# A decoder layer on one core: ternary weights turned in 32 bits, the batch loop reordered, part of the causal mask on GpSimd, the last chunk stored by tiles

## The chip, the cores and the metric

The kernel runs on one core of a Trainium2 chip. The metric is device microseconds of one launch. TensorE multiplies, VectorE (DVE) and ScalarE (ACT) read PSUM and work elementwise, GpSimd (POOL) works elementwise on SBUF and issues DMAs of its own queue, SyncE (SP) issues the other DMAs.

## The reference, cut to what matters

One decoder layer on x (8 batches x 256 positions x 512 channels). The change touches the first sublayer and the output of the last.

```
def act_quant(x):    s = 127 / max(|x|) per row;      return clip(round(x*s), -128, 127) / s
def weight_quant(w): s = 1 / mean(|w|);               return clip(round(w*s), -1, 1) / s
def bitlinear(x, w): return act_quant(x) @ weight_quant(w).T
qkv = bitlinear(x, w_qkv)                              # 16 heads of 32
attn = where(tril, q @ k.T * 32**-0.5, -9e15)
out = softmax(attn) @ v
x = layernorm(x + bitlinear(out, w_proj))
x = layernorm(x + long_convolution(ctx, ctx, x))       # not touched
x = layernorm(x + routed_experts(x) + shared_expert(x))  # 8 experts, 2 per row; only its output is touched
```

## The kernel before, in words

Each engine has a program written out by hand; semaphores order them, and each queue runs strictly in its order. Stage A is the attention, stage B the convolution, stage C the experts.

Stage A, start: SP loads the weights in pieces of four tiles (1 MB) and *x* in two pieces. VectorE sums the weights (weight_sums, L510), scales and rounds them to -1, 0, 1 in three operations per piece of four tiles (ternary, L523 to L525), writing bf16. TensorE turns two tiles at a time (turn_weights, L705), ScalarE copies them to wT (weights_out). qkv turns the quantized inputs (L717), multiplies queries and keys (L733), then values (L740). VectorE scales queries and keys (scale_qk, L562), ScalarE writes their high parts (high_in, L410), GpSimd the low parts (low_parts, L338), and 14 DMAs of SP (stack, L267 and L270), six of GpSimd (stack_low, L347 and L349) and four copies of ScalarE (copy_piece, L424) stack high and low parts of each head under one another, so that one product gives a precise score. A memset by GpSimd puts a row of ones under the stacked keys of each of two buffers (L363, L368).

Each batch b runs through eight pairs of heads. Scores of a pair (scores): two bf16 products put the mask -1e30 on the diagonal blocks of each head in PSUM (L795, L796), two products add the scores (L800, L801). ScalarE takes the exponential (L458), TensorE multiplies with the values (L813, L814), ScalarE copies the result out (L443), TensorE turns it (turn_values, L824), ScalarE copies rows (L449), VectorE normalises them (attention_rows, L613, L617). In the second half of the batch TensorE computes the scores of batch b+1 a first time, head by head with rows and columns exchanged (scores_for_max, L759 to L762), and VectorE takes their maxima (row_max, L570); L574 joins the maxima, TensorE turns them (turn_max, L770), ScalarE negates them (max_columns, L436) and SP puts them as one more row under the stacked queries (L274). At the end of batch b stand qkv of batch b+2 and quantize_rows of the result (L624 to L632). Batch b+1 turns that result (turn_rows, L778), projects it (project, L785), adds *x* (residual, L582) and normalises it; the power -1/2 in it is GpSimd's (rstd_guess, L353). GpSimd also reverses the context of stage B (reverse, L360) in batches 6 and 7.

Stage C ends with two passes of the shared expert for each of four chunks of 256 rows. Beside them GpSimd fetches the routed results, VectorE adds them with their weights (weighted, L1871 and L1876), takes mean and variance (statistics), GpSimd the power, VectorE scale and shift (scales, L1918 to L1926), and ScalarE normalises and SP stores a chunk (finish_rows). The last chunk goes through finish_last after the last products.

Of the kernel before, what the change touches and what calls it, by code (L numbers as in the profile page):

```python
# [18 lines left out]
P = 128  # L19
# [5 lines left out]
def build(nc, A):  # L25
# [8 lines left out]
    PAIRS = H // 2  # L34
    WT = 3 * C // P
# [25 lines left out]
    with ExitStack() as ctx:  # L61
# [29 lines left out]
        mask_s = sb("mask_s", [P, P], BF16)  # L91
        xq_t = sb("xq_t", [P, TB, C])
# [19 lines left out]
        pt = sb("pt", [P, 2, 2, N + P])  # L112
# [5 lines left out]
        aq = sb("aq", [P, TB, C], BF16)  # L118
        aT = sb("aT", [P, KC, N], BF16)
# [12 lines left out]
        krow = nc.dram_tensor("krow", (HK, KP), F32, kind="Internal").ap()  # L132
        where[0] = cin_at
        cin = sb("cin", [P, NT + 1, C])
        wraw_at = where[0]
        wraw = sb("wraw", [P, WALL, C])
        wtern = sb("wtern", [P, WALL, C], BF16)
# [48 lines left out]
        exp_done = sem("exp_done")  # L186
        pv_done = sem("pv_done")
# [23 lines left out]
        def turn_bank(i):  # L211
            return i if i < WT // 2 else 4 + i - WT // 2

# [9 lines left out]
        def low_done(eng, b):  # L223

            for half in range(2):
                eng.wait_ge(s_low[b % 2][half], stacked(b, LOW[half]))

# [17 lines left out]
        def _(sp):  # L245
            sp.dma_start(wraw[:, 0:WCH, :], wqkv_v[:, 0:WCH, :]).then_inc(s_w[0], 16)
            sp.dma_start(xs[:, 0:2 * TB, :], x_tok[:, 0:2 * TB, :]).then_inc(s_x[0], 16)
            for i in range(1, WT // WCH):
                sp.dma_start(wraw[:, i * WCH:(i + 1) * WCH, :], wqkv_v[:, i * WCH:(i + 1) * WCH, :]).then_inc(s_w[i], 16)
            sp.dma_start(wraw[:, WT:WALL, :], wproj_v).then_inc(s_w[WT // WCH], 16)  # L250
            sp.dma_start(xs[:, 2 * TB:NT, :], x_tok[:, 2 * TB:NT, :]).then_inc(s_x[1], 16)
# [3 lines left out]
            def stack(b, e):  # L255
# [3 lines left out]
                if b == 1:  # L259
                    sp.wait_ge(s_wT, WALL // 2)  # L260
# [25 lines left out]
            ahead(1, 1)  # L286
# [3 lines left out]
            for b in range(2, B - 2):  # L290
                ahead(b, b % 2)
                at = each * (b - 2)
                stack_done(sp, b + 2)
                low_done(sp, b + 2)
                sp.dma_start(cin[:, at + 1:at + 1 + each, :], ctx_tok[:, at:at + each, :]).then_inc(s_cin, 16)
            ahead(B - 2, 0)
# [7 lines left out]
        def _(pool):  # L304
# [6 lines left out]
            nc.gpsimd.memset(cx[:], 0.0).then_inc(s_const, 1)  # L311
            nc.gpsimd.memset(mhalf[:], -0.5).then_inc(s_const, 1)
# [28 lines left out]
            def stack_low(b, e):  # L341

                for j in range(HG):
                    rows = slice(DH * j, DH * (j + 1))
                    if j == 0:
                        pool.wait_ge(lo_ready, OG // 2 * (b + 1))
                    nc.gpsimd.dma_start(out=stack_rows(kst, e, 2, j), in_=real[rows, NG:2 * NG, :]).then_inc(s_low[e][j // 2], 16)  # L347
                    if j >= 2:
                        nc.gpsimd.dma_start(out=stack_rows(qst, e, 1, j), in_=real[rows, 0:NG, :]).then_inc(s_low[e][j // 2], 16)  # L349
# [13 lines left out]
            nc.gpsimd.memset(kst[0][KS:KS + 1].bitcast(F32), 1.0).then_inc(ones_row, 1)  # L363
            pool.wait_ge(ones_row, 1)
            low_parts(0)
            stack_low(0, 0)
            pool.wait_ge(s_wT, WALL // 2)
            nc.gpsimd.memset(kst[1][KS:KS + 1].bitcast(F32), 1.0).then_inc(ones_row, 1)  # L368
            pool.wait_ge(ones_row, 2)
            low_parts(1)  # L370
            stack_low(1, 1)

            def batch(b, e):
                if not (isinstance(b, int) and b == 0):
                    rstd_guess(b - 1)
                if not (isinstance(b, int) and b + 2 >= B):
                    low_parts(b + 2)
                    pool.wait_ge(st_ps, PAIRS * (b + 1))
                    stack_low(b + 2, e)
                elif b == B - 2:  # L380
                    pool.wait_ge(s_cin, 16 * (B - 4))
                    reverse(range(0, 10))
                else:
                    reverse(range(10, NT))
# [5 lines left out]
        def _(act):  # L390

            def weights_out(i):
                act.wait_ge(s_wT_ps, i + 1)
                nc.scalar.activation(wT[:, :, 2 * i * P:(2 * i + 2) * P].rearrange("p k (t o) -> p t k o", o=P),
                                     bankbf(turn_bank(i))[:, 0:2 * KC * P].rearrange("p (t k o) -> p t k o", t=2, k=KC),
                                     ACT.Copy).then_inc(s_wT, 1)

            def columns_in(b):
                act.wait_ge(xT_ps, b + 1)
                nc.scalar.activation(xqT[:].rearrange("p k (t n) -> p t k n", n=P),  # L400
                                     bankbf(6).rearrange("p (t k n) -> p t k n", t=TB, k=KC), ACT.Copy).then_inc(xT_sb, 1)
                act.wait_ge(r_ps, b + 1)
                nc.scalar.activation(rs[:], psum[:, 7, 0:N], ACT.Copy).then_inc(r_sb, 1)
# [8 lines left out]
            def values_in(b, e):  # L412
                for t in range(TB):
                    act.wait_ge(v_ps, TB * b + t + 1)
                    nc.scalar.activation(vx[e][:, t, 0:H * VW].rearrange("p (h v) -> p h v", v=VW)[:, :, 0:DH], psum[:, 6 + t, :].rearrange("p (h d) -> p h d", d=DH),
                                         ACT.Copy, scale=vinv[e][:, t:t + 1]).then_inc(v_sb, 1)
# [34 lines left out]
            def softmax(b, e):  # L451
                for p in range(PAIRS):
                    n = PAIRS * b + p
                    act.wait_ge(st_ps, n + 1)
                    if not (isinstance(b, int) and n < 2):
                        act.wait_ge(pv_done, n - 1)
                    s = 2 * (p % 2)
                    nc.scalar.activation(pt[:, p % 2], psum[:, s:s + 2, 0:N + P], ACT.Exp, scale=SCALE).then_inc(exp_done, 1)  # L458
                    if p:
                        values_out(b, p - 1)  # L460
                    if p < 4 and b < B - 1:
                        copy_piece(b + 1, 1 - e, p)
                    if p >= 3 and p % 2:
                        rows_out(b, (p - 3) // 2)
                    if p == 2 and not (isinstance(b, int) and b == 0):
                        attn_columns(b - 1)
                values_out(b, PAIRS - 1)
                rows_out(b, NG - 1)

            def batch(b, e):  # L470
                softmax(b, e)
                if not (isinstance(b, int) and b == B - 1):
                    max_columns(b + 1)
                if not (isinstance(b, int) and b + 2 >= B):
                    columns_in(b + 2)
                    high_in(b + 2)
                    values_in(b + 2, e)

            for i in range(WT // 2):
                weights_out(i)  # L480
            columns_in(0)
            high_in(0)
            values_in(0, 0)
            copy_piece(0, 0, 0)
            copy_piece(0, 0, 1)
            columns_in(1)
            copy_piece(0, 0, 2)
            copy_piece(0, 0, 3)
            values_in(1, 1)
            for i in range(WT // 2, WALL // 2):  # L490
                weights_out(i)
            max_columns(0)
            high_in(1)
# [5 lines left out]
        def _(dve):  # L499
# [8 lines left out]
            def weight_sums(i):  # L508
                dve.wait_ge(s_w[i], 16)
                return nc.vector.tensor_reduce(wsum[:, i * WCH:(i + 1) * WCH], wraw[:, i * WCH:(i + 1) * WCH, :], X, ALU.add,  # L510
# [1665 lines left out]
```

## Time and profile before

| what | us |
|---|---|
| median of 3 runs (lowest, highest) | 1063.37 (1062.89, 1067.82) |
| profiled execution | 1061.71 |
| its span | 1059.8 |
| L574 of batches 0 to 7 in it | 70.67, 98.34, 131.04, 163.73, 196.42, 229.11, 261.81, 294.50 |
| first product of stage B | 338.11 |
| end of the last product of TensorE | 1046.0 |
| busy: TensorE, VectorE, ScalarE, GpSimd | 943.3, 759.3, 465.6, 312.4 |

Times are from one execution by the hardware profiler. A busy share is an average over stages with different limits. "[1.02 <-PE psum L733]" at a row's end is idle time of the engine before it and what ended it. "x4" merges four instructions; the time is that from the first start to the last end.

### The profile page before, as it was taken

What the parts mean: (1) busy time and instruction counts of PE and PEld (TensorE: products, weight loads), DVE (VectorE), ACT (ScalarE), POOL (GpSimd) and SP (SyncE); (2) the same over time, 40 slices, a digit from 0 to 9 for tenths busy, and PEclk for the clock granted to TensorE, in tenths of its full rate; (3) what the DMA queues carried; (4) which work ended last, traced back from release to release, by engine and by line L of the source; (5) the groups of instructions that cost most, each with busy time, mean ns of one, the idle gap of its engine ahead of it and who ended that gap; (6) DMA issues with size and microseconds to landing.
All of it is one profiled execution on the core that took longest, in us unless ns stands there. A gap on an engine that the chain in (4) does not pass through costs nothing.

```text
span 1059.8 us, 18908 instructions
## 1 busy us (share of the span) xinstructions
PE 943.3 (89%) x6636; PEld 818.7 (77%) x6652; DVE 759.3 (72%) x1511; ACT 465.6 (44%) x747; POOL 312.4 (29%) x469
## 2 busy tenths in 40 slices
PE   0679999998984999999578989999999999999994
PEld 0567777777763877777467989999999999999994
DVE  6675887878655699999897552577667667665666
ACT  1525676656651300000255212466566666662332
POOL 2431233311331477777442056000000000005332
PEclk9959999999996999999789999999999999999998
DMA  8323444335501143434400055477888788845333
GB/s 319 75 58 69 103 101 101 90 92 140 140 1 44 50 128 110 129 112 128 140 28 1 2 208 203 150 244 244 290 264 281 257 261 279 248 161 167 120 120 119
DMA packets 80577, 153.17 MB, mean 145 GB/s; under 512 B 7576, under 2 KB 35352, under 8 KB 80512
## 3 DMA queue, kind: packets, MB, share of 16 engines
q1 hardware_dynamic: 73088, 129.23, 39.6%
q0 software_dynamic: 7424, 23.08, 7.3%
q8 instruction: 41, 0.67, 0.3%
q14 instruction: 24, 0.20, 0.1%
HBM read 98.06 MB, written 33.11 MB: 124 GB/s over the span
## 4 chain that ended last, share of the span: by engine, by line
PE 36%; DVE 8%; POOL 3%; issue 2%; ACT 1%; DMA 1%; POOLq 0%; ACTq 0%
PE psum L2068 19%; PE psum L2101 11%; POOL xg L1502 3%; PE psum L2079 3%; PE psum L1995 2%; DVE hl L1829 1%; DVE stats L1687 1%; DVE xs L1681 1%; DVE xl L1818 1%; PE psum L1987 1%; DVE n L1699 0%; DVE hr L1827 0%; ACT hh L1575 0%; DVE got L1871 0%; ACT xh L1544 0%
## 5 line engine op out<-in xcount | busy, mean ns | idle before, releaser
L1138 PE MATMUL psum<-kv,toep 128*128 128x288 f32 x640 | 155.4, 406 | 0.8 <-ACT cT L1036 0.8
L1138 PEld LDWEIGHTS psum<-kv,toep 128*128 128x128 f32 x640 | 121.6, 190 | 34.5 <-ACT cT L1036 1.0
L1511 POOL DMA_INDIRECT got<-yg,slot_i x32 | 32.6, 1018 | 343.4 <-DMA yg<-yout 301.8
L2068 PE MATMUL psum<-xh,wh_g 128*128 128x256 f32 (+1 forms) x384 | 111.1, 289 | 3.5 <-issue 3.5
L1575 ACT ACTIVATE hh<-hr 128x256 fp32r<-128x256 f32 (+1 forms) x96 | 40.2, 418 | 157.8 <-DVE hr L1827 157.8
L2068 PE MATMUL psum<-xl,wh_u 128*128 128x256 f32 (+1 forms) x384 | 108.7, 283 | 0.0
L2068 PE MATMUL psum<-xh,wh_u 128*128 128x256 f32 (+1 forms) x384 | 108.4, 282 | 0.0
L2068 PE MATMUL psum<-xl,wh_g 128*128 128x256 f32 (+1 forms) x384 | 108.3, 282 | 0.0
L2068 PE MATMUL psum<-xh,wl_u 128*128 128x256 f32 (+1 forms) x384 | 108.2, 282 | 0.0
L2068 PE MATMUL psum<-xh,wl_g 128*128 128x256 f32 (+1 forms) x384 | 107.8, 281 | 0.0
L2101 PE MATMUL psum<-wh_d,hh 128*128 128x512 f32 (+1 forms) x213 | 83.9, 394 | 0.0
L2101 PE MATMUL psum<-wh_d,hl 128*128 128x512 f32 (+1 forms) x213 | 83.8, 393 | 0.0
L2101 PE MATMUL psum<-wl_d,hh 128*128 128x512 f32 (+1 forms) x213 | 83.0, 390 | 0.0
L1829 DVE TENSOR_TENSOR hl<-hr,hh 128x256 fp32r<-128x256 f32 (+1 forms) x96 | 48.8, 508 | 47.5 <-ACT hh L1575 47.5
L570 DVE TENSOR_REDUCE cx<-psum 128x3 f32<-128x384 f32 x128 | 66.2, 554 | 22.3 <-PE psum L762 20.4
L2068 PEld LDWEIGHTS psum<-xh,wh_g 128*128 128x128 f32 (+1 forms) x384 | 69.1, 180 | 5.2 <-issue 4.2
L1043 ACT ACTIVATE kv<-cT 128x256 f32 (+1 forms) x32 | 13.2, 416 | 134.5 <-PE psum L1138 134.4
L2068 PEld LDWEIGHTS psum<-xh,wl_u 128*128 128x128 f32 (+1 forms) x384 | 69.8, 182 | 0.0
L2068 PEld LDWEIGHTS psum<-xl,wh_g 128*128 128x128 f32 (+1 forms) x384 | 69.1, 180 | 0.8
L458 ACT ACTIVATE pt<-psum 128x768 f32<-128x768 f32 x64 | 51.5, 805 | 40.9 <-PE psum L801 40.1
L2068 PEld LDWEIGHTS psum<-xh,wl_g 128*128 128x128 f32 (+1 forms) x384 | 69.5, 181 | 0.0
L2068 PEld LDWEIGHTS psum<-xh,wh_u 128*128 128x128 f32 (+1 forms) x384 | 69.5, 181 | 0.0
(303 smaller groups left out, 2518.5 us busy)
## 6 DMA issues: line engine op xcount, KB each, us to landing
stg_g<-in_wg SPq DMA_DIRECT2D x23, 704.0 KB, 5.5
stg_u<-in_wu SPq DMA_DIRECT2D x23, 704.0 KB, 5.8
stg_d<-in_wd SPq DMA_DIRECT2D x23, 512.0 KB, 4.2
xg<-zero SPq DMA_DIRECT2D x32, 312.0 KB, 3.7
toep<-krow SPq DMA_DIRECT2D x32, 256.0 KB, 3.4
xrow<-xg SPq DMA_DIRECT2D x16, 512.0 KB, 4.9
yg<-yout SPq DMA_DIRECT2D x16, 512.0 KB, 5.7
qst<-hi SPq DMA_DIRECT2D x48, 128.0 KB, 2.4
```

Source lines behind the costliest of these rows:

```text
L458: nc.scalar.activation(pt[:, p % 2], psum[:, s:s + 2, 0:N + P], ACT.Exp, scale=SCALE).then_inc(exp_done, 1)
L570: ins = nc.vector.tensor_reduce(cx[:, :, h], psum[:, 7 - h % 2, 0:N + P].rearrange("p (a n) -> p a n", n=P), X, ALU.max)
L1043: nc.scalar.activation(kv[e][:, :, DIAG:PAIRN], a[:, :, ds(I * h, I)], ACT.Square).then_inc(kv_sq, 1)
L1138: ins = mm(psum[:, 4 * e + lb, :].rearrange("p (b n) -> p b n", n=YROW)[:, :, 0:PAIRN], toep[e][:, d], kv[e][:, mb * B:(mb + 1) * B, :], s ...
L1502: nc.gpsimd.indirect_dma_start(out=xg_rows, out_offset=bass.IndirectOffsetOnAxis(slot_i[:, w, t:t + 1], 0), in_=xs[:, t, :], in_offset=Non ...
L1511: nc.gpsimd.indirect_dma_start(out=got[i % 2][:, t, w, :], out_offset=None, in_=yg_rows, in_offset=bass.IndirectOffsetOnAxis(slot_i[:, w, ...
L1575: nc.scalar.activation(hh[j.e][0:w, f, :], hr[0:w, f, :], ACT.Copy).then_inc(hh_ready, 1)
L1829: tt(hl[j.e][0:w, f, :], hr[0:w, f, :], hh[j.e][0:w, f, :].bitcast(F32), ALU.subtract).then_inc(hl_ready, 1)
L1995: ins = nc.tensor.transpose(psum[:, TR + t, k * P:(k + 1) * P], xrow[r.e][:, t, k * P:(k + 1) * P], ident[:])
L2068: ins = mm(psum[0:w, f, i * J:(i + 1) * J], ww[j.wp][i][:, k, f0:f0 + w], xx[j.xe][:, k, :], start=(k == 0 and ww is wh and xx is xh), sto ...
L2079: ins = mm(psum[:, i, 0:F], xx[j.xe][:, k, 0:P], ww[j.wp][i][:, k, :], start=(k == 0 and ww is wh and xx is xh), stop=(k == KC - 1 and ww ...
L2101: ins = mm(psum[:, DN + t, :], aa[j.e][0:w, f, t * P:(t + 1) * P], ww[j.wp][2][0:w, f, :], start=(f == 0 and aa is hh and ww is wh and (al ...
```

## The change

- Ternary weights stay 32-bit values around the rounding constant and are turned as such, two tiles at a time; two VectorE operations per two tiles instead of three per four. ScalarE subtracts the constant while copying. The memsets for the rows of ones go to ScalarE. The first piece of *x* holds one batch instead of two.
- The start is reordered: inputs are turned before the weights; queries and keys of batch 0 follow the first four pairs of weight tiles; heads of batch 0 come between the queries and keys of batch 1; the projection weights are turned in batch 0.
- In the batch the values of batch b+1 stand at its head, the inputs of b+2 are turned before the last pair's values, heads come one or two at a time, values trail scores by two pairs, and there are three buffers of exponentials. Rounded rows and rounded inputs share their buffers.
- Pairs 2 to 7 have no mask products; GpSimd writes zeros over the exponentials above the diagonal (two selects per pair), and values wait for them. rstd_guess stands between masks 6 and 7. stack_low for the next batch stands at the head of GpSimd's batch.
- The last chunk: the rows of the chunk before it go between the hidden parts of the last pass, and the last chunk is finished and stored by tiles of 128 rows.

```
-                        ins = nc.tensor.transpose(bankbf(turn_bank(i))[:, at:at + P], wtern[:, 2 * i + t, k * P:(k + 1) * P], identb[:])
+                        ins = nc.tensor.transpose(psum[:, turn_bank(i) + t, k * P:(k + 1) * P], weight_tiles(i)[:, t, k * P:(k + 1) * P], ident[:])
...
-                link(nc.vector.tensor_scalar(wraw[:, part, :], wraw[:, part, :], MAGIC, 1.0, ALU.subtract, ALU.min))
-                nc.vector.tensor_scalar(wtern[:, part, :], wraw[:, part, :], -1.0, None, ALU.max).then_inc(s_tern, 1)
+                link(nc.vector.tensor_scalar(tiles, tiles, wscale[:, w:w + 1], MAGIC, ALU.mult, ALU.add))
+                nc.vector.tensor_scalar(tiles, tiles, MAGIC + 1.0, MAGIC - 1.0, ALU.min, ALU.max).then_inc(s_tern, 1)
...
+            def mask(b, p):
+                n = PAIRS * b + p
+                pool.wait_ge(exp_done, n + 1)
+                for at in (0, N):
+                    diagonal = pt[:, n % PT, :, at:at + P]
+                    ins = nc.gpsimd.affine_select(out=diagonal, in_=diagonal, compare_op=ALU.is_ge, fill=0.0, base=0,
+                                                  pattern=[[0, 2], [1, P]], channel_multiplier=-1)
+                ins.then_inc(mask_done, 1)
...
             def batch(b, e):                                   # GpSimd
+                if b + 1 < B:
+                    pool.wait_ge(lo_ready, OG // 2 * (b + 2))
+                    stack_low(b + 1, 1 - e, 0)
+                    stack_low(b + 1, 1 - e, 1)
+                for p in range(ADDED, PAIRS):
+                    mask(b, p)
+                    if p == 6 and b:
+                        rstd_guess(b - 1)
+                    if b == B - 1:
+                        reverse(range(p + 4, p + 5))
+                if b + 2 < B:
+                    low_parts(b + 2)
...
             def batch(b, e):                                   # TensorE
+                if ahead:
+                    values_of_inputs(b + 1, 0)
...
+                scores(b, e, 0)
+                if ahead:
+                    values_of_inputs(b + 1, 1)
...
+                scores(b, e, 1)
+                scores(b, e, 2)
+                if b == 0:
+                    turn_weights(WT // 2)
+                values(b, e, 0)
+                scores(b, e, 3)
+                if b == 0:
+                    turn_weights(WT // 2 + 1)
+                values(b, e, 1)
+                turn_values(b, 0)
+                if b:
+                    turn_rows(b - 1)
+                scores(b, e, 4)
+                turn_values(b, 1)
+                values(b, e, 2)
+                if b:
+                    project(b - 1)
+                for p in range(5, PAIRS):
                     scores(b, e, p)
+                    heads(1)
+                    turn_values(b, p - 3)
+                    heads(1)
+                    values(b, e, p - 2)
+                    heads(2)
+                values(b, e, PAIRS - 2)
+                heads(1)
+                turn_values(b, PAIRS - 3)
+                heads(1)
+                if b + 2 < B:
+                    rows_in(b + 2)
                 values(b, e, PAIRS - 1)
+                heads(1)
                 turn_values(b, PAIRS - 2)
+                heads(1)
                 turn_values(b, PAIRS - 1)
+                if b + 2 < B:
+                    queries_and_keys(b + 2, range(0, 2))
                 if not final:
                     turn_max(b + 1)
+                if b + 2 < B:
+                    queries_and_keys(b + 2, range(2, OG))
...
+            rows_in(0)
+            for i in range(4):
                 turn_weights(i)
+            queries_and_keys(0, range(OG))
+            for i in range(4, WT // 2):
                 turn_weights(i)
+            for t in range(TB):
+                values_of_inputs(0, t)
+            rows_in(1)
+            for o in range(OG):
+                queries_and_keys(1, [o])
+                if o == 2:
+                    weight_total(1)
+                max_heads(0, 0, [o])
+            max_heads(0, 0, range(OG, H))
             turn_max(0)
...
+                        if isinstance(j.n, int) and j.n == NJ - 1:       # VectorE, stage C
+                            if f == 0:
+                                finish_rows(NA - 2)
+                            if f == 1:
+                                weighted(NA - 1)
+                            if f == 2:
+                                scales(NA - 2)
```

## Rows read from the trace of the kernel before

**Rows 1.** The page: granted clock of TensorE in 40 slices of the span.
```profile
PEclk9959999999996999999789999999999999999998
```
**Rows 2.** Stretch between two turns: busy PE, PEld, DVE, ACT, POOL; granted clock; DMA share, GB/s.
```profile
131.04:163.73 32.69, 29.94 (x280) 23.57 (x280) 26.37 (x62) 21.25 (x35) 8.89 (x11) 1.00 0.35 82
```
**Rows 3.** Order of time, the start: start us, us, engine, line, operation.
```profile
12.15 2.29 DVE L510 TENSOR_REDUCE wsum<-wraw 128x4 f32<-128x2048 f32 x1 [0.38 <-DMA wraw<-in_w_qkv]
14.77 2.29 DVE L510 TENSOR_REDUCE wsum<-wraw 128x4 f32<-128x2048 f32 x1 [0.34 <-DMA wraw<-in_w_qkv]
...
24.10 1.23 DVE L524 TENSOR_SCALAR wraw<-wraw 128x2048 f32<-128x2048 f32 x1
26.68 4.55 POOL L363 MEMSET kst<- 1x4096 f32 x1
27.81 4.50 DVE L524 TENSOR_SCALAR wraw<-wraw 128x2048 f32<-128x2048 f32 x1
...
37.61 3.67 PE L733 MATMUL psum<-xqT,wT 128*128 128x256 bf16 x32 [0.32 <-ACT xqT L400]
42.70 0.65 SPq L267 DMA_DIRECT2D qst<-hi  x1
53.46 1.33 SPq L267 DMA_DIRECT2D kst<-hi  x2
...
69.41 1.23 DVE L570 TENSOR_REDUCE cx<-psum 128x3 f32<-128x384 f32 x2 [0.25 <-PE psum L762]
70.67 0.18 DVE L574 TENSOR_TENSOR cx<-cx 128x16 f32<-128x16 f32 x1
...
341.24 0.60 PE L1121 MATMUL psum<-ident,cin 128*128 128x128 f32 x4
```
**Rows 4.** Order of time, from one turn to the next.
```profile
131.04 0.17 DVE L574 TENSOR_TENSOR cx<-cx 128x16 f32<-128x16 f32 x1
135.32 1.47 DVE L562 TENSOR_TENSOR real<-psum,rs 128x512 f32<-128x512 f32 x2 [1.02 <-PE psum L733]
136.75 4.97 POOL L338 TENSOR_TENSOR real<-real,hi 128x512 fp32r<-128x512 f32 x4 [7.95 <-ACT hi L410]
...
139.36 0.22 PE L795 MATMUL psum<-mask_st,identb 128*128 128x128 bf16 x1
139.56 0.36 PE L800 MATMUL psum<-qst,kst 97*128 97x256 f32 x1
140.05 0.23 PE L795 MATMUL psum<-mask_st,identb 128*128 128x128 bf16 x1
142.28 1.77 POOL L347 DMA_DIRECT2D kst<-real  x3 [0.56 <-POOL real L338]
147.26 1.67 PE L785 MATMUL psum<-wT,aT 128*128 128x512 bf16 x7 [0.62 <-ACT aT L429]
...
161.31 0.66 PE L813 MATMUL psum<-pt,vx 128*64 128x256 f32 x4
162.48 0.23 PE L759 MATMUL psum<-mask_s,identb 128*128 128x128 bf16 x1
163.73 0.18 DVE L574 TENSOR_TENSOR cx<-cx 128x16 f32<-128x16 f32 x1
```
**Rows 5.** Order of time, the start: a select, and a maximum beside a memset.
```profile
5.02 0.28 POOL L322 TENSOR_SCALAR_AFFINE_SELECT mask_st<-mask_st 128x128 bf16<-128x128 bf16 x1
59.53 3.51 POOL L368 MEMSET kst<- 1x4096 f32 x1 [10.80 <-ACT wT L394]
59.70 0.56 DVE L570 TENSOR_REDUCE cx<-psum 128x3 f32<-128x384 f32 x1
```
**Rows 6.** Order of time, the last pair's rows of batch 7 and the end.
```profile
318.25 0.60 ACT L449 ACTIVATE orow<-psum 128x512 f32<-128x512 f32 x1 [0.53 <-PE psum L824]
...
1040.98 1.40 DVE L1871 SCALAR_TENSOR_TENSOR got<-got,gate,xs 128x512 f32<-128x512 f32 x2
1055.04 1.52 ACT L1565 ACTIVATE xs<-xs,shift,rstd 128x512 f32<-128x512 f32 x2 [0.59 <-DVE shift L1926]
```

More of the change, by code:

```diff
@@ L34, in build @@
     PAIRS = H // 2
+    ADDED = 2
     WT = 3 * C // P
@@ L289, in _ @@
             each = NT // parts
-            for b in range(2, B - 2):
+            for b in range(1, B - 3):
                 ahead(b, b % 2)
-                at = each * (b - 2)
+                at = each * (b - 1)
                 stack_done(sp, b + 2)
@@ L473, in batch @@
                     max_columns(b + 1)
-                if not (isinstance(b, int) and b + 2 >= B):
-                    columns_in(b + 2)
+                if b + 2 < B:
                     high_in(b + 2)
-                    values_in(b + 2, e)
-            for i in range(WT // 2):
+            act.wait_ge(s_const, 8)
+            for e in range(2):
+                nc.scalar.activation(kst[e][KS:KS + 1].rearrange("p h n -> p (h n)"), ones[0:1, 0:1].to_broadcast([1, H * N]),
+                                     ACT.Copy).then_inc(ones_row, 1)
@@ L563, in scale_qk, with row_max @@
                                             rs[:].unsqueeze(1).to_broadcast([P, 2, N]), ALU.mult).then_inc(real_ready, 1)
-            def row_max(b, pairs):
-                for h in range(2 * pairs[0], 2 * pairs[-1] + 2):
+            def row_max(b, heads):
+                for h in heads:
                     dve.wait_ge(s_ps, H * b + h + 1)
@@ L635, in batch @@
             def batch(b, e):
-                fixed = isinstance(b, int)
-                first, final = fixed and b == 0, fixed and b == B - 1
-                project_next = not (fixed and b + 2 >= B)
+                first, final, project_next = b == 0, b == B - 1, b + 2 < B
                 if project_next:
@@ L673, in _ @@
             quantize_out(0)
-            for i in range(WT // WCH):
+            for i in range(WT // 2):
                 ternary(i)
+            scale_qk(0, 0)
             quantize(1)
@@ L828, in batch, with heads @@
             def batch(b, e):
-                fixed = isinstance(b, int)
-                final = fixed and b == B - 1
+                final, ahead = b == B - 1, 1 <= b < B - 1
+                parts = iter(range(H))
+                def heads(n):
+                    if not final:
+                        max_heads(b + 1, 1 - e, [next(parts) for _ in range(n)])
+                if ahead:
+                    values_of_inputs(b + 1, 0)
                 if not final:
                     pe.wait_ge(real_ready, OG // 2 * (b + 2) - OG // 4)
-                if not (fixed and b == 0):
+                if b:
@@ L1642, in _ @@
                 passes_after(job)
-                for i in range(NA - 3, NA):
+                for i in range(NA - 3, NA - 1):
                     finish_rows(i)
+                act.wait_ge(shift_ready, NA)
+                row = xs[:, JT * FO[-1], :]
+                nc.scalar.activation(row, row, ACT.Identity, bias=shift3[(NA - 1) % 2][:, 0:1], scale=rstd3[(NA - 1) % 2][:, 0:1])\
+                  .then_inc(fin_ready, 1)
             @block.vector
```

373 lines of the change are left out of this document (221 added, 152 removed).

## The prediction, on record before the result

> **What bounds the kernel now.** I read the page first, then busy time by stretches, then the order of time where the change touches, and last the end. The span is 1059.8 us and the profiled execution 1061.71, so 1.9 lie around the span; the median of the runs shown, 1063.37, is 1.7 above that execution. The change touches the first 338 us (attention) and the last 25; the expert products between them stay as they are. [rows 1] show the granted clock in 40 slices: 9 almost everywhere, 5 in the slice from 53 to 79 us.
>
> Attention has three parts. The start, to the first "turn" (my word for L574, which joins the column maxima of a batch; T0 to T7 in the table), takes 70.67 us [rows 3]. Between T0 and T1 lie 27.7 us. From T1 to T7 six batches take 32.69 us each; TensorE is busy 29.94 of each and VectorE 26.37 [rows 2, 4]: two near bounds, little air. The tail then runs to 338.
>
> **The start.** Batch 0's part of *x* ahead of the second weight piece is now half of the former megabyte. VectorE waited for each weight piece; the second and third, a megabyte each, came 2.6 us apart [rows 3]. So the third sum begins 1.3 earlier, at 13.5, and, as before, 4.3 later the first ternary operation, or 4.5 with the rounding of batch 0 moved in: 17.9. Ternary weights took nine operations of 1.23 to 1.28, but one of them 4.50, while GpSimd's memset of one row of kst took 4.55 [rows 3]. Now there are twelve on half the elements, 0.62 to 0.64 each. The memsets have gone to ScalarE, idle until 24 us, and queries wait for four of six pairs: 17.9 + 4 x 1.3 = 23.1.
>
> Here the Trainium skill bears on the row: "SBUF — State Buffer", section "Who interferes with whom", says that VectorE's two-port operations and any GpSimd operation exclude each other for the whole instruction. By it all of the 3.27 us come back, as in my sum; what it says against the change stands with the rivals.
>
> The weights are now turned as 32-bit values. Four such 128x128 transposes took 0.60 at 2.4 GHz [rows 3], so eight take 1.2 at most, 0.9 if their ends overlap: under the 1.3 of VectorE, which hides them; without that cover they would cost 0.2 to 0.5 in each of four pairs. The first query product begins at 23.1 + 0.9 + 1.0 (ScalarE's copy) + 0.3 = 25.3, not 37.61 [rows 3].
>
> The rest follows that. The high parts end 5.1 after the first product (SP's first stack transfer at 42.70); the 14 transfers take SP 12.1 (42.70 to 54.79 [rows 3]); landing adds 2.4: 25.3 + 5.1 + 12.1 + 2.4 = 44.9 for the second half of the heads (the 16 products for the maxima). The first eight, among the queries and keys of batch 1, start at about 38.6 (values of batch 0 copied at 35.6, columns of batch 1 and a stack copy 3.0) and take 8 x 0.8: also 45. Eight more at VectorE's 0.5 and the last maximum of 1.2 give T0 = 50. At 1.2 GHz a pair of maxima took 1.48 with its wait [rows 3], 0.74 each, and a query tile would take 0.85: T0 = 58. The clock fell at about 54, after TensorE had been nearly idle from 52 to 56; the new order leaves no gap above 2 us there, so I take 2.4 GHz and add 1.5 for handovers that I have not counted: 51.5.
>
> Batch 0 gets longer. Its third stack copy now stands behind more on ScalarE: 5.4 (start of the first exponential) + 5 x 0.75 + two weight copies 2.0 + three stack copies 3.0 + output copies 1.6 + handovers 1.3 = T0 + 17.0 for the first head. From there 16 heads at 0.36, five values at 0.81 (together 1.17 [rows 4]), five turnings at 0.25, two score pairs at 0.49 and the turning of inputs 0.95 make 13.0, the last maximum 0.9: 30.9, not 27.7. T1 = 51.5 + 30.9 = 82.4 against 98.34, so -16; bounds -9.5 (1.2 GHz) and -17.5.
>
> **The batches.** Removed: the masks of six of eight score pairs, 0.20 of 0.69 per pair [rows 4], 1.2 us of TensorE. Added: twelve GpSimd selects of 128x256. No row shows that form: 128x128 took 0.28 [rows 5], the lower bound if all of that is fixed; a 512-wide subtraction took 1.24 (4.97 for four [rows 4]), so half, 0.62, above. I take 0.42 (0.28 half fixed), 0.9 per pair.
>
> But the wait counts, not the work. In POOL's queue mask 2 stands behind four low parts and six stack transfers of the next batch. After the turn at 131.04 the low parts began at 136.75 and transfers ran from 142.28 to 145.5 [rows 4]. VectorE had waited 1.02 for the first query product [rows 4], which now comes ahead of the turn; so low parts start at T + 4.7, end at 9.7, transfers end at 9.7 + 0.56 + 3.2 = 13.5, mask 2 at 14.4. Values 2 wait for it (TensorE could begin them at 12.5) and end at 15.3; behind them in TensorE's queue stand the projection of the last batch, whose residual VectorE needs ahead of the first maximum, and all heads. Before, the projection began at T + 16.2 (147.26 [rows 4]): only 0.9 is won.
>
> From there to the next turn it was 163.73 - 147.26 = 16.5. Out: one score pair (0.69) and the masks of three (0.6). In: values of pair 7 (0.81), one turning of values (0.25) and that of inputs (0.95), which come ahead of the turn now. Net 17.2. TensorE's waits for maxima in this stretch, some 1.1 together, may go, since heads come one at a time. A new wait may replace them: mask 7 stands behind the power that GpSimd computes for the norm, which needs the variance, which VectorE takes after the twelfth maximum; late by 0 to 0.8, it delays values 7, two heads and the turn. So 16.1 to 17.2, and the period is 31.4 to 32.5. I take 32.1: 6 x 0.6 = -3.6; bounds -8 and, with selects of 0.62 (0.8 a period), +3. TensorE's saved work mostly turns into waiting.
>
> **Last batch and end.** Batch 7 has no heads. With three buffers of exponentials and six pairs without masks the chain of pairs, 24.3 from T7 to the end of the last row copy at 318.85 [rows 6], takes about 22, and the normalising that stood ahead of the last rows (1.5) is done earlier: -3.5, bounds -1.5 and -4.5. At the end VectorE still has two chunks to finish when TensorE stops at 1046.0. Now the rows of chunk 6 (5.4 us from 1040.98 [rows 6]) go ahead of hidden part 1, and the weighted sum of chunk 7 (2.9) ahead of part 2, so TensorE's last products wait: part 2 ends near 1048.5, TensorE near 1051. By tile VectorE then needs add, statistics, power and scale, and the last half goes out at about 1055.7, not 1056.6 (the two of 1055.04 [rows 6]): -1, bounds -2.5 and +1.5.
>
> Sum: -16 - 3.6 - 3.5 - 1 = -24.1, from 1061.7 to 1037.6 in the profiled execution; as the median of runs 1039.
>
> **Rivals.**
> 1. The batches gain too. TensorE's 29.94 less 1.2 and VectorE's 26.37 speak for it, the chain through POOL against. If values 2 found mask 2 done (12.5 instead of 14.4), the period would be 30.2: 11 us more, 1028.
> 2. The start gives less: the clock falls during the heads, as before, or transfers land later. Then -9.5 there, 1045.5; with a period of 32.7 and nothing at the end 1050.
> 3. No change: start -9.5 (6.5 lost), TensorE's waits stay beside the longer stretch (15.3 + 17.2 + 1.1 = 33.6: 9 lost), the tail and end at their bounds (4.5): 1059.
> 4. Slower: selects and VectorE shut each other out, as the memset did with the operation of 4.50 [rows 3]. If each of twelve selects held VectorE for its own length *s*, a period would grow by 12 *s* less what VectorE has free in the heads (14.0 us, work 16 x 0.47 + 3.6 = 11.1: 2.9). To eat 24 us it must grow by 4: from *s* = 0.58 on. At 0.42 it costs 2.1 x 6 and leaves 1052; at 0.62, 4.5 x 6 = 27 and 1066; above 0.66 it is slower by more than 0.5%. Against it: every select would have to meet such an operation, and VectorE's work in the heads is mostly maxima from PSUM, which took 0.56 beside a GpSimd memset too [rows 5].
>
> The skill's rule named above is this rival's mechanism. It excepts reductions, and the row of the maximum agrees; rounding and scaling it does not except.
>
> **How the numbers follow.** The forecast has 0.60; rival 1 0.13, rival 2 0.15, rival 3 0.07, rival 4 0.05. Predicted is 1039; the range reaches down to rival 1 at 1028 and up over rival 2 to 1051, which leaves out 3 and 4 and some of both ends. A measurement of this kernel tells about 0.5% (5 us) from no change. Faster by more: 0.60 + 0.13 + 0.15 and 0.01 of rival 4, 0.89; within 0.5%: rival 3, 0.07; slower: 0.04.
>
> **What would show it.** In the new profile the first query product should begin near 25, T0 lie near 51 and T1 near 82, without an operation of 4.50. Six turns should be some 32 apart, mask 2 behind GpSimd's stack transfers and TensorE idle ahead of values 2 and values 7. TensorE's last product should come some 5 us closer to the end than before. The prediction is wrong if turns are closer than 31 or further than 33 apart, if T1 is above 89, or if a select takes more than 0.6.

## The result, and the profile after

The change makes the kernel faster, by about half of what was forecast: median 1052.70 us of 4 runs (1048.62 to 1054.57) against 1065.59 (1062.89 to 1067.86) beside it, a ratio of 0.9887 (95% interval 0.9863 to 0.9910). The prediction was 1039 with a range of 1028 to 1051, so the median lies above the range. The profiled execution took 1053.57 (span 1051.8) and is set against 1061.71 (span 1059.8) of before. These two lie 8.1 apart and the medians 12.9: the execution before is below each of the four runs beside the changed kernel, the one after 0.9 above its median. The four runs of the changed kernel stand in the order of their mean granted clock: 1048.62 at 0.961, 1051.83 at 0.958, 1053.57 at 0.953, 1054.57 at 0.951.

The prediction's own steps, read from the two traces. A turn is L639 now; "last gather" is the last indirect fetch ahead of the end.

| stretch | before | after | change | forecast |
|---|---|---|---|---|
| start, to T0 | 70.67 | 54.48 | -16.2 | -19.2 |
| batch 0, T0 to T1 | 27.67 | 36.11 | +8.4 | +3.2 |
| six batches, T1 to T7 | 196.2 | 191.8 | -4.4 | -3.6 |
| last batch and tail, T7 to stage B | 43.6 | 44.2 | +0.6 | -3.5 |
| stages B and C, to the last gather | 699.3 | 701.0 | +1.7 | 0 |
| last gather to the end | 22.4 | 24.2 | +1.8 | -1.0 |
| sum | | | -8.1 | -24.1 |

So 16 us are missing in the traces (11 by the medians), spread over the stretches: 3.0 at the start, 5.2 in batch 0, 4.1 in the tail, 1.7 in the untouched stages, 2.8 at the end; the six batches gave 0.8 more.

The page, granted clock in 40 slices, against [rows 1]:

```profile
PEclk9979999999877999999699999999999999999997
```

Stretches, with columns as in [rows 2]: batch 0, two batches, the last batch with the tail.

```profile
54.48:90.59 36.11, 30.52 (x227) 23.52 (x229) 20.78 (x39) 22.00 (x35) 12.55 (x22) 0.81 0.33 74
...
152.44:183.93 31.49, 28.08 (x255) 22.12 (x255) 27.98 (x62) 21.08 (x35) 13.52 (x23) 1.00 0.47 118
183.93:217.34 33.41, 29.72 (x255) 22.62 (x255) 27.18 (x63) 21.13 (x35) 13.98 (x23) 0.95 0.45 111
...
282.40:326.55 44.15, 23.93 (x152) 15.41 (x154) 24.23 (x68) 14.07 (x24) 13.49 (x27) 0.71 0.00 1
```

The reader sees that in none of them TensorE is busy throughout, and that the clock column goes with the lost time: 0.81 in batch 0, 0.95 in the longer of two equal batches, 0.71 in the tail.

The start and batch 0 in order of time, against [rows 3]:

```profile
13.26 2.29 DVE L568 TENSOR_REDUCE wsum<-wraw 128x4 f32<-128x2048 f32 x1 [0.34 <-DMA wraw<-in_w_qkv]
17.70 0.75 DVE L583 TENSOR_SCALAR wraw<-wraw,wscale 128x1024 f32<-128x1024 f32 x1
25.84 3.65 PE L816 MATMUL psum<-xqT,wT 128*128 128x256 bf16 x32 [1.30 <-ACT wT L418]
41.22 0.29 PE L852 MATMUL psum<-mask_s,identb 128*128 128x128 bf16 x1 [2.83 <-DMA qst<-real]
54.48 0.18 DVE L639 TENSOR_TENSOR cx<-cx 128x16 f32<-128x16 f32 x1
62.06 0.58 PE L897 MATMUL psum<-qst,kst 97*128 97x256 f32 x1 [2.17 <-ACT pt L480]
62.98 1.93 PE L785 MATMUL psum<-ident,wproj 128*128 128x128 f32 x8
75.24 1.05 ACT L447 ACTIVATE kst<-hi 32x1024 fp32r<-32x1024 f32 x1
76.50 0.22 PE L852 MATMUL psum<-mask_s,identb 128*128 128x128 bf16 x1 [2.43 <-issue]
```

Up to 25.84 the forecast holds within 0.6 (13.5, 17.9, 25.3), and no operation of 4.50 is left. Then the first head of batch 0 waits for a transfer until 41.22 and not 38.6, and the first head of batch 1 comes at 76.50, 22.0 behind T0 and not 17.0, when the third stack copy of 75.24 has ended. Eight turnings of projection weights take 1.93; where the clock was up, in the kernel with unread products below, 1.05.

A batch in order of time, against [rows 4]; 166.21 and 197.97 are values 2 of two batches, 181.39 values 7:

```profile
165.38 2.39 POOL L368 TENSOR_SCALAR_AFFINE_SELECT pt<-pt 128x256 f32<-128x256 f32 x6
166.21 0.66 PE L915 MATMUL psum<-pt,vx 128*64 128x256 f32 x4 [1.47 <-POOL pt L368]
167.24 1.67 PE L881 MATMUL psum<-wT,xqT 128*128 128x512 bf16 x7 [0.16 <-issue]
181.39 0.66 PE L915 MATMUL psum<-pt,vx 128*64 128x256 f32 x4 [0.29 <-POOL pt L368]
...
196.64 0.49 POOL L360 DMA_DIRECT2D qst<-real  x1
197.13 2.58 POOL L368 TENSOR_SCALAR_AFFINE_SELECT pt<-pt 128x256 f32<-128x256 f32 x6
197.97 1.00 PE L915 MATMUL psum<-pt,vx 128*64 128x256 f32 x4 [1.49 <-POOL pt L368]
199.72 2.59 PE L881 MATMUL psum<-wT,xqT 128*128 128x512 bf16 x7 [0.33 <-issue]
```

Mask 2 stands right behind the last transfer, as forecast, and values 2 wait 1.5 for it. Behind the same wait the projection took 1.67 in one batch and 2.59 in the next: the clock fell there in two batches of six, which are 33.3 to 33.4 long; the other four are 30.1 to 31.8. A select took 0.41 (the median of 96; the smaller one of [rows 5] took 0.28), the pair 0.77 where nothing held it (0.42 and 0.9 forecast).

The end of the last batch, and of the kernel, against [rows 6]:

```profile
303.23 0.70 POOL L374 TENSOR_TENSOR r<-ve,mhalf 128x2 f32<-128x2 f32 x1 [2.18 <-DVE ve L661]
303.88 0.61 POOL L381 COPY cin<-cin 128x512 f32<-128x512 f32 x1
305.26 0.66 PE L915 MATMUL psum<-pt,vx 128*64 128x256 f32 x4 [1.16 <-POOL pt L368]
...
1034.17 0.50 PE L2271 MATMUL psum<-wh_d,hh 128*128 128x512 f32 x1 [1.46 <-DVE hl L1973]
1034.51 0.39 PE L2271 MATMUL psum<-wh_d,hl 128*128 128x512 f32 x1
1034.74 0.40 PE L2271 MATMUL psum<-wl_d,hh 128*128 128x512 f32 x1
1038.30 0.80 PE L2271 MATMUL psum<-wh_d,hh 96*128 96x512 f32 x1 [3.17 <-DVE hl L1973]
...
1042.31 0.63 PE L2271 MATMUL psum<-wh_d,hh 96*128 96x512 f32 x1
1042.74 0.63 PE L2271 MATMUL psum<-wh_d,hl 96*128 96x512 f32 x1
1043.83 0.69 DVE L2062 TENSOR_TENSOR xs<-xs,psum 128x512 f32<-128x512 f32 x1 [2.02 <-PE psum L2271]
```

The last row copy comes at T7 + 24.7 (before 318.25, T7 + 23.8): three buffers and six pairs without mask products won nothing. At the end TensorE waits 1.46 and 3.17 for hidden parts 1 and 2. From the start of one product to the next it is then about 0.43, which was 0.23 before the second wait, so VectorE waits 2.02 for the last tile.

### The profile page after: what moved, and what is told of

The parts are those of the page before. It is cut to its first block, busy times and chain, and to the rows that moved or that the text cites. A ratio compares the mean times of both kernels' runs of the same rounds, so it can differ in the third digit from the quotient of the medians.

```text
span 1051.8 us, 18640 instructions
## 1 busy us (share of the span) xinstructions
PE 941.8 (90%) x6444; PEld 813.4 (77%) x6460; DVE 759.4 (72%) x1521; ACT 471.5 (45%) x748; POOL 343.5 (33%) x565
## 4 chain that ended last, share of the span: by engine, by line
PE 37%; DVE 8%; POOL 3%; issue 2%; ACT 1%; DMA 1%; DVEq 0%
PE psum L2238 19%; PE psum L2271 12%; POOL xg L1641 3%; PE psum L2249 3%; PE psum L2165 2%; DVE hl L1973 1%; DVE stats L1831 1%; PE psum L2157 1%; DVE xs L1825 1%; DVE xl L1962 1%; DVE n L1843 0%; PE psum L2189 0%; DVE hr L1971 0%; DVE got L2022 0%; ACT hh L1715 0%
## 5 line engine op out<-in xcount | busy, mean ns | idle before, releaser
L1715 ACT ACTIVATE hh<-hr 128x256 fp32r<-128x256 f32 (+1 forms) x96 | 40.1, 418 | 166.4 <-DVE hr L1971 166.4
L2238 PEld LDWEIGHTS psum<-xl,wh_u 128*128 128x128 f32 (+1 forms) x384 | 69.6, 181 | 0.0
```

The lines of the kernel that those rows point to most:

```text
L1715: nc.scalar.activation(hh[j.e][0:w, f, :], hr[0:w, f, :], ACT.Copy).then_inc(hh_ready, 1)
L2238: ins = mm(psum[0:w, f, i * J:(i + 1) * J], ww[j.wp][i][:, k, f0:f0 + w], xx[j.xe][:, k, :], start=(k == 0 and ww is wh and xx is xh), sto ...
```

## The experiments

The theory after the traces: the work went off as planned, but the new order opens gaps in TensorE's queue, and behind a gap the clock falls to 1.2 GHz; beside that the selects bring waits that cost more than the mask products they save, and the end's order is wrong. The rivals: the waits alone cost the time, whatever the clock does; or VectorE or the transfers are the bound. Each kernel is the changed one with the edit shown. Ratios are to the kernel before, run beside each; the changed kernel has 0.9863 to 0.9910.

**Three pairs masked by TensorE.** `ADDED = 2` becomes `3` (and the reversals ahead of the last batch seven, not six).

> Pair 2 of each batch gets its causal zeros from TensorE again, as pairs 0 and 1 do (three of eight pairs added, five selected); nothing else differs from the changed kernel. Theory: in a batch values 2 wait some 1.5 us for mask 2, which stands behind the low parts' transfers in POOL's queue; with 0.2 us of mask products in its place the wait goes, no turn is 33.4 apart any more, and six periods of 32.0 become about 30.7: 1042 to 1046 in all. Rival: the transfers of the stacks hold the heads anyway, periods stay at 31.7 and only the two long ones shrink: 1049 to 1051.

1048.44 (0.9846; 0.9823 to 0.9869), above the theory's 1042 to 1046, with an interval that overlaps that of the changed kernel. The periods from T2 on are 31.0 to 31.3, six take 186.0: 5.8 less, and none is 33. The mean of the six, 31.0, lies between theory (30.7) and rival (31.7). That the long ones went is not shown to be the edit's doing: the kernel with VectorE's new order, below, has the batches of the changed kernel and no long one either, and against its 188.6 the edit won 2.6. And batch 0 took 40.3. T0 came at 51.05, with a clock of 1.00 from 38 to 50, what the forecast had at 2.4 GHz (51.5); and then:

```profile
72.00:86.00 14.00, 14.00 (x79) 11.37 (x78) 7.47 (x18) 4.42 (x7) 2.19 (x6) 0.51 0.01 2
```

Behind the wait for the first head (2.67 until 71.19) TensorE is busy for the whole of 14 us at 1.2 GHz. What T0 had won was lost again.

**Mask 7 ahead of the power.**

```
-                    if p == 6 and b:
+                    if p == 7 and b:
                         rstd_guess(b - 1)
-                    if b == B - 1:
+                    if b == B - 1 and p < 6:
                         reverse(range(p + 4, p + 5))
+                if b == B - 1:
+                    reverse(range(10, 12))
```

> GpSimd takes mask 7 ahead of the power for the norm in every batch, and in the last batch ahead of the two last reversals as well. Theory: in the last batch values 7 wait 1.2 us and the turning behind them for mask 7, which stands behind the power (3.23 us after exponential 7's end) and a reversal; the end of attention comes 2 us sooner, and a batch gains 0 to 0.3: 1049.5 to 1052. Rival: the normalising of the batch before waits for the later power and takes back what values 7 win: within 0.5 us of the changed kernel.

1050.68 (0.9874; 0.9852 to 0.9896): not to be told from the changed kernel. In the last batch the wait of values 7 for the select went, and mask 7 of the last batch came at T7 + 20.7 and not 22.0, but the last row copy stayed at T7 + 24.8. Inconclusive as to size; the place that I had named for the tail's loss is at most a part of it.

**Projection weights turned at the end of batch 0.**

```
-                if b == 0:
-                    turn_weights(WT // 2)
                 values(b, e, 0)
...
                     turn_max(b + 1)
+                if b == 0:
+                    turn_weights(WT // 2)
```

The second turn and both copies on ScalarE move likewise.

> The projection's weights are turned and copied at the end of batch 0, behind its last maxima, and not between its first pairs. Theory: the two turns (1.93 us each at 1.2 GHz, and 0.5 of waiting) and the two copies on ScalarE (1.1 each) stand ahead of the third stack copy, which lets go the first head at 76.50; without them the first head comes at about 71, and 2 us are paid at the batch's end: T1 near 87, 1049 to 1051. Rival: the first head then waits for the stack's transfers, which share the DMA engines, until 75 or later: T1 at 90 or more, 1053 to 1056.

1054.16 (0.9895; 0.9875 to 0.9916): not to be told from the changed kernel, and above the theory's 1049 to 1051. The number is the rival's, but its reason is not what happened. The first head came at 71.83 and T1 at 87.45, as the theory has it; but batch 1 took 33.13 and not 30.07 (TensorE waits 1.67 for the weight copies at 94.19), and T2 is 120.58 against 120.66. What stood ahead of the first head was paid in full behind it.

**VectorE's order at the end.**

```
-                            if f == 0:
-                                finish_rows(NA - 2)
                             if f == 1:
-                                weighted(NA - 1)
+                                finish_rows(NA - 2)
                             if f == 2:
+                                weighted(NA - 1)
                                 scales(NA - 2)
```

> In the last job VectorE finishes the rows of chunk 6 behind hidden part 1, not behind part 0, and the weighted sum of chunk 7 and the scales behind part 2. Theory: TensorE's waits of 1.5 and 3.2 us and the 2.3 us of products at 1.2 GHz behind them go; the last product comes near 1037 of the old time, VectorE goes on without a wait and the second tile's statistics end 3 to 4 us sooner: 1049 to 1050. Rival: VectorE's own work (5.4 + 2.9 + 1.0 and two tiles of 1.8) is the bound, the order only moves it, and the gain stays under 1 us.

1049.77 (0.9859; 0.9837 to 0.9880). From the last gather to the end 21.1, not 24.2: in the trace the 3 us of the theory, and 1.2 less than before the change, about what the forecast had hoped for. In whole runs its interval overlaps that of the changed kernel. The rows show why it is not more:

```profile
1038.07 0.80 PE L2270 MATMUL psum<-wh_d,hh 96*128 96x512 f32 x1 [2.00 <-DVE hl L1973]
...
1041.69 0.68 DVE L2061 TENSOR_TENSOR xs<-xs,psum 128x512 f32<-128x512 f32 x1
1043.43 0.68 DVE L2061 TENSOR_TENSOR xs<-xs,psum 128x512 f32<-128x512 f32 x1
```

TensorE still waits, and still falls to 1.2 GHz, but nobody waits for it: VectorE goes from one operation to the next. The rival is right that VectorE is the bound then.

**The old end put back** (all of the change's edits behind the last job undone).

> The changed kernel with the end of the kernel before: the rows of chunk 6 and the weighted sum of chunk 7 behind the hidden parts, both tiles finished and sent together. Theory: as it was built the new end costs 1.8 us (24.2 and not 22.4 from the last gather on), because TensorE waits for hidden part 2 and then runs at 1.2 GHz; so the old end gives 1050 to 1052, less good than the reordered new end (1049.8 median). Rival, the forecast's: the new end wins a microsecond, and with the old one the time is 1053 to 1055.

1049.64 (0.9861; 0.9835 to 0.9887), and 22.4 from the last gather on, to the tenth what it was before. In the trace the new end is thus worth +1.8, not -1; in whole runs the intervals overlap.

Up to stage C the changed kernel, this one and the one with VectorE's new order are the same program. Batch 0 of this one, then of that one:

```profile
52.65:88.61 35.96, 29.82 (x227) 23.14 (x229) 21.03 (x39) 22.00 (x35) 12.67 (x22) 0.84 0.34 75
54.23:94.71 40.48, 35.29 (x228) 26.94 (x229) 21.05 (x39) 22.09 (x35) 12.67 (x22) 0.70 0.29 66
```

With the 36.11 of the changed kernel that is 4.5 us between equal programs, and the longest has the lowest clock. Of their six periods one, none and (in the changed kernel) two are above 33. So a stage of a single trace says little about an edit where the clock differs.

**Products that nobody reads.** They fill TensorE's gaps and change no result:

```
+            def unread(bank, n):
+                for _ in range(n):
+                    mm(psum[:, bank, 0:P], identb[:], mask_st[:], start=True, stop=True, skip_group_check=True)
...
+                if b == 0:
+                    unread(4, 34)
                 scores(b, e, 2)
```

> The changed kernel, with products that nobody reads (128x128, some 0.06 us each) put into TensorE's gaps of attention: 44 ahead of the first head of batch 0, 34 ahead of the third score pair and 40 ahead of the first head of batch 1, 24 ahead of values 2 of each batch, 44 ahead of the last batch, 212 in the three gaps behind its values. All else is computed as before. Theory: what batch 0 and two of the six batches lost beyond the plan is the clock, which falls to 1.2 GHz behind such a gap; held at 2.4 GHz, T0 comes near 53, batch 0 takes 31 to 32 and not 36 to 40, no period is above 32, the tail takes 41 and not 44 to 46: 1038 to 1043. Rival: the clock falls for another reason or TensorE's waits are what costs; then batch 0 stays at 36 to 40 and the time within 2 us of the changed kernel, or above it, as the products come on top.

1040.04 (0.9779; 0.9757 to 0.9802): 12 us from products that do no work. Stretches of batch 0 and of the last batch with the tail, and then two of 2 us around T0:

```profile
54.91:87.69 32.78, 30.63 (x301) 24.62 (x303) 20.83 (x40) 22.01 (x35) 12.47 (x22) 0.94 0.37 82
276.64:317.20 40.56, 34.71 (x432) 28.69 (x435) 24.33 (x68) 14.06 (x24) 13.71 (x28) 1.00 0.01 2
```

```profile
50.00:52.00 2.00, 1.47 (x14) 1.15 (x14) 1.78 (x4) 0.00 (x0) 0.00 (x0) 0.98 0.01 4
52.00:54.00 2.00, 2.00 (x13) 1.80 (x12) 1.57 (x3) 0.00 (x0) 0.00 (x0) 0.50 0.00 0
```

The clock is 0.94 and 1.00 in place of 0.81 and 0.71; batch 0 is 3.3 shorter, the tail 3.6, and five periods are 31.76 to 31.78 with the wait of values 2 still in them. So those 1.5 us of waiting stay, and the two long batches were the clock. T0 (54.91) won nothing: the clock had fallen ahead of the products there, which at 1.2 GHz held the first head until 42.61 (41.22 without them), and it fell again at 52, where no gap of TensorE was as long as 1 us. Not each fall stands behind a gap.

**No selects.** `ADDED = 8`, so that all pairs are masked by TensorE.

> All eight pairs of a batch get their causal zeros from TensorE again; no select is left on GpSimd, and the order is otherwise that of the changed kernel. Theory: the selects save 0.2 us of TensorE for each pair but bring the wait of values 2 and of values 7, so that without them a period is 31.9 to 32.3 (31.3 with three pairs added, 0.2 for each of five more, less 0.3) and the time 1049 to 1054, the same as with selects. Rival, that the selects carry the gain of the batches: periods of 32.7 and more, 1057 to 1060.

1045.40 (0.9825; 0.9802 to 0.9848): below the theory's range, and 0.6% faster than the changed kernel, with intervals apart. The selects are a loss. A period of the kernel without selects, and what values (L911 here, L915 in the changed kernel) waited for in the whole run, first without selects, then in the changed kernel:

```profile
149.71:180.67 30.96, 29.31 (x279) 23.40 (x279) 26.26 (x64) 21.00 (x35) 8.85 (x11) 1.00 0.48 121
```

```profile
  issue: 2.7, 14
  ACT pt L476: 0.8, 1
  ACT ot L462: 0.8, 2
```

```profile
  POOL pt L368: 28.7, 27
...
```

(These sums count weight loads beside products; products alone waited 12.9 for the selects, 13 times.) TensorE is 1.2 busier than in the stretch from 152.44 to 183.93 of the changed kernel, and the period is 0.5 to 2.5 shorter. Six periods take 184.2; with the selects, and with the clock up all the time, they took 188.6 (VectorE's new order), and before the change 196.2. So the gain of the batches did not come from the selects but from what else the change did there, the order and the third buffer of exponentials, which no run takes apart.

VectorE shows something too. Groups by line, one batch of the changed kernel, then one without selects: the rounding of rows and the scale of values.

```profile
L606 DVE TENSOR_SCALAR xq_t<-xs,qs 128x512 f32<-128x512 f32 x2 | 1.8, 923 | 0.0
...
L615 DVE TENSOR_SCALAR vinv<-amax,wmean 128x2 f32<-128x2 f32 x1 | 1.0, 1021 | 0.0
```

```profile
L602 DVE TENSOR_SCALAR xq_t<-xs,qs 128x512 f32<-128x512 f32 x2 | 0.9, 484 | 0.0
...
L611 DVE TENSOR_SCALAR vinv<-amax,wmean 128x2 f32<-128x2 f32 x1 | 0.2, 247 | 0.0
```

In this batch a rounding beside selects took 0.44 more, about one select (0.41), while a maximum took 0.55 in both kernels. The Trainium skill, "SBUF — State Buffer", section "Who interferes with whom", says just that: two-port operations of VectorE and GpSimd's shut each other out for a whole instruction, and reductions are excepted; the rows agree. It is the mechanism of rival 4, with 1.65 us in this batch and not a select each time. This batch shows it most: in three others a rounding took 0.57 and the scale 0.57 to 0.58, and VectorE then waited 1.2 us or more for the projection; in this one it waited 0.13.

**Three edits together, and with the products.** Pair 2 added, mask 7 first, the new order at the end; then the same with unread products in the gaps left.

> Three edits together: pair 2 masked by TensorE, mask 7 ahead of the power, and VectorE's finishing behind hidden parts 1 and 2. Theory: they lie in different places and add up, 4.3 + 2.0 + 2.9 from 1052.7: 1043 to 1045, with batch 0 still at 36 to 40. Rival: the first two share one wait and what is won in the batches is lost in the tail: 1046 to 1048.

> The three edits, and the products that nobody reads in the gaps that are left (not ahead of values 2, which wait no more). Theory of the clock: batch 0 at 31 to 32 instead of 40 and a tail of 41 on top of the three edits: 1031 to 1036. Rival, without the clock: 1043 to 1046 as the three edits alone.

1041.37 (0.9780; 0.9759 to 0.9800) and 1031.76 (0.9694; 0.9672 to 0.9717). The edits add up and, by the medians, to a little more than the theory's 1043 to 1045 (from T2 to T6 periods of 30.7 to 30.9), and the held clock gives another 9.6 by the medians. Batch 0 and the tail of the first, then of the second:

```profile
52.57:90.28 37.71, 31.61 (x231) 24.45 (x233) 21.01 (x39) 22.11 (x35) 11.93 (x20) 0.80 0.32 71
```

```profile
272.74:317.70 44.96, 24.85 (x156) 16.94 (x158) 24.61 (x68) 14.06 (x24) 13.39 (x26) 0.72 0.00 1
```

```profile
52.50:85.83 33.33, 31.47 (x305) 25.55 (x307) 20.76 (x40) 22.00 (x35) 11.96 (x20) 0.91 0.36 80
```

```profile
267.77:307.10 39.33, 33.57 (x412) 27.59 (x414) 24.61 (x68) 13.96 (x24) 13.40 (x25) 1.00 0.01 2
```

In the profiles batch 0 is 4.4 shorter and the tail 5.6, with all else in the queues the same.

**Which selects.** Two kernels with the new order at the end and unread products (none ahead of the first head of batch 0): without selects, and with selects for pairs 4, 5 and 6 alone:

```
-    ADDED = 2
+    SELECTED = (4, 5, 6)
...
-                added = p < ADDED
+                added = p not in SELECTED
```

> No select (all pairs masked by TensorE), the reordered end, and the products that nobody reads in the gaps of batch 0, the last batch and behind its values; none ahead of the first head of batch 0. Theory: what was won one by one adds up: 1045.4, less 3 at the end, 3 to 4 in batch 0 and 5 to 6 in the tail: 1032 to 1035, periods 31.0. Rival: without selects TensorE is the bound in the batches and the held clock gives less: 1036 to 1039.

> As the kernel without selects, but pairs 4, 5 and 6 are masked by GpSimd: pairs 2 and 3, whose masks stand behind the transfers, and pair 7, whose mask stands behind the power, stay with TensorE. Theory: selects that nobody waits for save 0.2 us of TensorE each: periods of 30.4 to 30.6, 1029 to 1032. Rival: TensorE's time is not what sets the period any more (VectorE, or the chain over the residual); periods stay at 31.0 and the time at that of the kernel without selects.

1033.67 (0.9708; 0.9692 to 0.9725) and 1030.41 (0.9683; 0.9665 to 0.9701), as the theory has the totals. Six batches took 184.4 and 182.6, 0.3 less for each and not the 0.6 of TensorE's work, so the rival is partly right; the intervals overlap. The second has the lowest median of the study, 3.2% under the kernel before, 2.1% under the changed one by their ratios; the three edits with products (0.9672 to 0.9717) are not to be told from it. It does products that nobody reads.

In the four kernels with unread products batch 0 took 32.8 to 33.4 and the last batch with the tail 39.2 to 40.6. In the seven without them that turn the projection weights at the same place it was 36.0 to 40.5 and 44.1 to 45.6.

## Why the prediction missed

**The start: right to the first head, then late by a transfer and the clock.** The chain of weights, rounding and turning came within 0.6 at each step. T0 is 3.0 late. The first head waits for a transfer until 41.22, where I had the copies last (38.6). And "the new order leaves no gap above 2 us there, so I take 2.4 GHz" failed: this wait is a gap of 2.83, and the granted clock was 0.52 from 41.0 to 44.5. From the first head to T0, in the changed kernel, with three added pairs, and with VectorE's new order at the end:

```profile
41.22:54.48 13.26, 11.69 (x94) 10.00 (x94) 8.79 (x18) 0.00 (x0) 0.00 (x0) 0.87 0.19 44
39.35:51.05 11.70, 10.14 (x94) 8.78 (x94) 8.80 (x18) 0.87 (x1) 0.00 (x0) 1.00 0.41 92
39.59:54.23 14.64, 13.23 (x94) 11.33 (x94) 8.98 (x19) 0.70 (x1) 0.00 (x0) 0.73 0.32 73
```

With the clock up the stretch takes 11.7; I had 12.9, handovers included, so T0 could come at 51.05 with a first head at 39.35. With the clock down longest it takes 14.6, and T0 is as late as in the changed kernel although the first head came 1.6 sooner. So the late transfer is only a part of the 3.0; the rest is the clock, less what I had allowed too much.

**Batch 0: the step that failed.** The same step, 2.4 GHz, stands unsaid behind the durations of batch 0 (16 heads at 0.36, five values at 0.81, 13.0 in all). There are two gaps above 2 us there, 2.17 and 2.43, both in the rows above, and the clock was 0.81. I had looked for gaps ahead of T0, where the clock had fallen before, and not behind it. T1 came at 90.59, above the 89 that I had named as a sign of being wrong, and 7.75 ahead of the old T1, where my bound for 1.2 GHz was 9.5. Of the 5.2 lost, 3.3 came back with the gaps filled; 1.7 of the other 1.9 is my chain on ScalarE: the third stack copy let go the first head at T0 + 18.7 (73.59) even then, not T0 + 17.0. It was rival 2, whose two conditions (the clock falls during the heads, a transfer lands later) both came true, with one place more than it names.

**The batches: right sum, wrong reason.** The mean period is 32.0 (forecast 32.1), mask 2 behind the transfers and values 2 behind mask 2 are as forecast, and the wait was 1.5. That the sum fits is luck. I took the selects as a small gain that mostly turns into waiting; they are a loss (30.7 a period without them, 31.4 with them where the clock stayed up), and what is won comes from the rest of the change. Two of the six batches were long for the clock. Single periods were as short as 30.07 and as long as 33.41, both beyond the 31 and 33 that I had named as signs of being wrong.

**The tail: forecast without the clock.** -3.5 was worked out at durations of 2.4 GHz; with the clock held the changed kernel takes 40.6, where the forecast is 40.1. In the changed kernel the clock was 0.71, before the change 0.80:

```profile
294.50:338.11 43.61, 24.54 (x186) 16.50 (x185) 24.85 (x68) 14.96 (x26) 9.54 (x16) 0.80 0.00 1
```

Why it is lower is not shown; it is not that the mask products are missing, for the kernel without selects, which has them all, took 45.4 at 0.71. That the clock is the loss is shown by the filled kernels, not by moving mask 7.

**The end: wrong sign.** I had part 2 end near 1048.5 of the old time, and so it did (1038.3, with 9.8 won before); what I left out is that TensorE's last twelve products run at 1.2 GHz behind the wait and that VectorE waits for them. TensorE stopped at 1043.8, 1053.6 of the old time, and not near 1051.

**The whole.** With the gaps of attention filled the changed kernel took 1040.0, 1.0 above the forecast. So close a match is partly luck: its T0 and its end were as late as without the products, and its six periods (189.0) 3.6 shorter than forecast.

**Stages B and C.** 1.7 us lie in the first products of B (0.9) and around the start of C (0.7), where PEclk differs; that this is the clock was read, not tried.

## What to carry to other kernels

When a change takes work from TensorE or moves waits, list each gap that it leaves in TensorE's queue, and price the work behind it at both clocks; here that was worth more than any single edit. Before work is taken from the busiest engine, look at what stands ahead of it in the queue of the engine that is to do it: a select behind transfers cost more than the product it replaced, and three selects that values hardly waited for (0.2 us in the whole run) won 0.3 us a period, not clear of noise. Move VectorE's finishing work behind what another engine waits for, and not ahead of it.

## What the runs showed of the hardware

Behind gaps of 1.5 us the granted clock fell in two batches of six and stayed up in four; in a kernel with the same batches (VectorE's new order at the end) it fell in none of six. After a gap of 2.7 us it stayed at 1.2 GHz through 14 us in which TensorE was never idle, and it fell at 52 us behind a stretch with 1.47 of 2 us busy. That the same program of batch 0 took 36.0, 36.1 and 40.5 us in three kernels goes with it (mean clock 0.84, 0.81, 0.70). Which gap makes the clock fall stays open.
